# A decoder layer with cross attention and an expert part: the row scatters wait for other events, and the row-number copy moves in between them

## The chip, the cores and the metric

The kernel runs on one core of a Trainium2 chip. The metric is the device time of one execution in microseconds (us); several executions are timed and the median counts. The program has five instruction streams: TensorE (PE, with its weight loads PEld), VectorE (DVE), ScalarE (ACT), GpSimd (POOL) and SyncE (SP). Each runs its own list in order. They meet only through semaphores.

## The reference, cut to what matters

```python
x = _layernorm(x + _L0_attn_ref(x, ...))            # gated linear attention, 32 batches of 128 tokens
x = _layernorm(x + _L0_xattn_ref(x, ctx_1024, ...)) # cross attention, 16 heads, one selected context row
x = _layernorm(x + _L0_ffn_ref(x, ...))             # 16 experts, 4 of them for each token

# cross attention
idx = jnp.argmax(scores, axis=-1)
mem = jnp.take_along_axis(kv, idx[..., None], axis=1)
logits = jnp.einsum('bhld,bmd->bhlm', qh, mk) * scale
attn = jax.nn.softmax(logits, axis=-1)

# experts
topw, topi = jax.lax.top_k(probs, K)                # K = 4
hmid = jax.nn.gelu(x @ w1e + b1e, approximate=False)
out = out + (hmid @ w2e + b2e) * ce[:, None]
```

Each of the 32 batches (128 tokens by 128 features) goes through the cross attention, then its router picks four experts for each token, and four copies of every token's row are written to a list in DRAM (`xs`) that is sorted by expert. The experts then work through that list in tiles of 128 rows.

## The kernel before, in words

There are three parts. The first is the linear attention, in 8 groups of 4 batches. The second is the cross attention with the router, one batch a step, in a software pipeline: at step t the five engines work on batches t+3 down to t-6. The third is the expert part (143 tiles in pairs) and the sum of the four results of a token.

The change is in the second part. `steps` (L243) runs it: steps up to 8 are written out, steps 9 to 28 are a hardware loop of four steps a round, and the last ones are written out again. The order inside a step is written by hand for each engine. What matters here is the following.

- **POOL** (`step`, L614). First `keys(t+1)` (L579): one instruction, L585, that spreads the keys of batch t+1 over four heads into `bd`. It waits for `aux_ready`, which DVE gives with `w` (L1572). Then `scatter(t-6)` (L588): four indirect DMAs (L604), one for each of a token's four experts, that write the rows of `xrow` to `xs`. Last `row_numbers(t-3)` (L607): a small copy (L612) of the row numbers of batch t-3 into `xrow`. It waits until the scatters of batch t-7, which used the same buffer, have landed (`scattered`).
- **PE** (`step`, L848). `greatest(t, j)` (L760), j = 0 to 3, multiplies the queries of four heads with `bd` (L766) and gives `L1_ps` each time. Before j = 0 stand `maxrows` (L774) and `values` (L792) of older batches; `logits`, `front` and the rest stand between the four.
- **DVE** (`step`, L1594). It first waits for `bank_ps`, PE's last matmul of a step, then `count_keys(t+1)` (L1570 and L1572, `w`), and a row of small operations. `maxima(t+1, j)` (L1560, the reduction L1565) takes the maxima of each `greatest` and gives `mx_ready`: j = 0 comes after the statistics of the normalisation (L1639), j = 1 after the router's index, then `normal` (L1537, L1545) writes `xrow` and gives `x2_ready`, then j = 2, and j = 3 ends DVE's step. `normal(t-3)` waits for the same `scattered` count of batch t-7 that the row-number copy waits for.
- **Pacing**. In the steps where `keys` also runs (`paced`, steps 6 to 30, 25 steps and 100 scatters) the second, third and fourth scatter wait for events of the same step: the first maximum, the normalised rows, and the fourth maximum. `pause` adds a semaphore increment, an instruction that only the sequencer executes. The scatters of steps 31 and after are not paced.
- After step 37 POOL issues the expert results (L631) one after another.

Of the kernel before, what the change touches and what calls it, by code (L numbers as in the profile page):

```python
# [8 lines left out]
def build(nc, A, out):  # L9
# [29 lines left out]
    with ExitStack() as ctx:  # L39
# [3 lines left out]
        def sem(name):  # L43
            return ctx.enter_context(nc.semaphore(name))
# [24 lines left out]
        NQ = NH // QD  # L69
# [153 lines left out]
        def s(name):  # L223
            if name not in S:
                S[name] = sem(name)
            return S[name]

        def pause(eng):


            eng.sem_inc(s("waits_over"), 1)
# [26 lines left out]
        def there(i, c):  # L258

            return not isinstance(i, int) or 0 <= c < B  # L260
# [185 lines left out]
        def _(pool):  # L446
# [132 lines left out]
            def keys(i, c):  # L579

                b, p = 4 * i + c, c % 4
                pool.wait_ge(s("klo_ready"), b + 1)
                pool.wait_ge(s("aux_ready"), b + 1)
                free(pool, "L2_ps", NQ * (b - 3))
                pool.tensor_tensor(bd[p][0:TOPS, :, :], src[p][0:TOPS, :].unsqueeze(1).to_broadcast([TOPS, QD, C]),  # L585
                                   bmask[0:TOPS, :].unsqueeze(2).to_broadcast([TOPS, QD, C]), ALU.mult).then_inc(s("bd_ready"), 1)

            def scatter(i, c, paced=False):  # L588

                b, p = 4 * i + c, c % 4  # L590
                pool.wait_ge(s("row_to"), b + 1)
                pool.wait_ge(s("slots_ready"), b + 1)
                pause(pool)
                for r in range(TOP):
                    if paced and r == 1:
                        pool.wait_ge(s("mx_ready"), NQ * (b + 7) + 1)
                        pause(pool)
                    if paced and r == 2:
                        pool.wait_ge(s("x2_ready"), b + 4)
                        pause(pool)  # L600
                    if paced and r == 3:
                        pool.wait_ge(s("mx_ready"), NQ * (b + 7) + NQ)
                        pause(pool)
                    pool.indirect_dma_start(words, bass.IndirectOffsetOnAxis(ap=slots[p][:, r:r + 1], axis=0),  # L604
                                            xrow[p][:, r, 0:RW], None).then_inc(s(f"scattered{p}"), 16)

            def row_numbers(i, c):  # L607

                b, p, q = 4 * i + c, c % 4, i + c // 4
                if not (isinstance(q, int) and q < 1):  # L610
                    pool.wait_ge(s(f"scattered{p}"), 16 * TOP * q)
                pool.tensor_copy(xrow[p][:, :, E:RW].bitcast(U32), results[:, bass.ds(b, 1), :].rearrange("p b k -> p k b")).then_inc(s("row_to"), 1)  # L612

            def step(i, c):  # L614
                if there(i, c + 1):
                    keys(i, c + 1)
                if there(i, c - 6):
                    scatter(i, c - 6, there(i, c + 1))
                if there(i, c - 3):
                    row_numbers(i, c - 3)  # L620

            steps(pool, step)
            scatter(0, B - 1)


# [1297 lines left out]
```

## Time and profile before

| what | value |
|---|---|
| median of 3 runs | 642.93 us (638.56 to 646.12) |
| the profiled execution | 641.17 us, span 639.4 us |
| mean granted TensorE clock | 0.925 |
| busy share of the span | PE 79%, DVE 67%, ACT 60%, POOL 63% |
| scatters L604 | 128, 127.8 us of POOL |
| expert results L631 | 143, 150.4 us of POOL |

Times inside the profile count from the span's start. The profiled execution is 1.8 us longer than its span and 1.8 us shorter than the median. Busy shares are means over stages with different limits. An idle time in square brackets stands before an instruction, and behind the arrow is what ended it by the profile; "issue" means that no event of the profile ended it. The notations `bd<-src,bmask` name what is written and what is read.

### The profile page before, as it was taken

What the parts mean: (1) busy time and instruction counts of PE and PEld (TensorE: products, weight loads), DVE (VectorE), ACT (ScalarE), POOL (GpSimd) and SP (SyncE); (2) the same over time, 40 slices, a digit from 0 to 9 for tenths busy, and PEclk for the clock granted to TensorE, in tenths of its full rate; (3) what the DMA queues carried; (4) which work ended last, traced back from release to release, by engine and by line L of the source; (5) the groups of instructions that cost most, each with busy time, mean ns of one, the idle gap of its engine ahead of it and who ended that gap; (6) DMA issues with size and microseconds to landing.
All of it is one profiled execution on the core that took longest, in us unless ns stands there. A gap on an engine that the chain in (4) does not pass through costs nothing.

```text
span 639.4 us, 16268 instructions
## 1 busy us (share of the span) xinstructions
PE 504.4 (79%) x4226; PEld 400.9 (63%) x4226; DVE 428.6 (67%) x1499; ACT 382.8 (60%) x1067; POOL 404.8 (63%) x495
## 2 busy tenths in 40 slices
PE   4777788778998888887887627888888888884986
PEld 2555556566775666766665416877777777773575
DVE  4868889955878887888877679655545454551155
ACT  3658689725776676776766404655555555552186
POOL 1776755400127676767767767777777777777491
PEclk9879899976989998999989756999999999998899
DMA  6000010011223333333324845433333333321692
GB/s 213 19 18 18 17 44 2 15 35 34 49 64 90 90 94 83 85 94 83 87 66 96 273 142 156 130 95 99 99 89 91 98 94 95 90 67 34 235 341 83
DMA packets 86502, 59.27 MB, mean 93 GB/s; under 512 B 39053, under 2 KB 76947, under 8 KB 86193
## 3 DMA queue, kind: packets, MB, share of 16 engines
q1 hardware_dynamic: 76624, 41.26, 23.2%
q0 software_dynamic: 8672, 16.87, 8.0%
q10 hardware_dynamic: 1152, 0.53, 0.3%
q8 instruction: 22, 0.36, 0.2%
q14 instruction: 32, 0.25, 0.1%
HBM read 32.24 MB, written 23.14 MB: 87 GB/s over the span
## 4 chain that ended last, share of the span: by engine, by line
issue 29%; POOL 18%; PE 14%; DVE 4%; DMA 4%; ACT 2%; POOLq 1%; ACTq 1%; SPq 0%; DVEq 0%
POOL xs L604 8%; POOL ys L631 7%; PE bank L1029 3%; DMA ys<-yout,xin 3%; POOL bd L585 2%; PE bank L1035 2%; PE bank L982 2%; PE bank L992 1%; DMA xs<-xrow,slots 1%; DVE mx L1565 1%; PE bank L766 1%; POOL xrow L612 1%; PE bank L783 1%; ACT yin L1334 1%; PE bank L804 1%
## 5 line engine op out<-in xcount | busy, mean ns | idle before, releaser
L631 POOL DMA_INDIRECT ys<-yout,xin x143 | 150.4, 1052 | 43.8 <-issue 41.1
L604 POOL DMA_INDIRECT xs<-xrow,slots x128 | 127.8, 998 | 66.1 <-issue 55.2
L982 PE MATMUL bank<-xinT,wcur 128*128 128x128 f32 x572 | 83.6, 291 | 31.1 <-issue 26.5
L1289 ACT ACTIVATE hid<-bank,wcur 128x128 f32<-128x128 f32 x286 | 81.6, 368 | 38.9 <-PE bank L992 36.3
L1821 DVE COPY wcur<-wall 128x642 f32 x143 | 66.8, 510 | 54.5 <-DVE yout L1831 54.0
L982 PEld LDWEIGHTS bank<-xinT,wcur 128*128 128x128 f32 x572 | 72.2, 198 | 43.9 <-issue 40.1
L1185 ACT ACTIVATE Ex<-bank 77x512 f32<-77x512 f32 x128 | 71.6, 586 | 24.5 <-PE bank L783 13.3
L1565 DVE TENSOR_REDUCE mx<-bank 128x4 f16<-128x308 f32 x128 | 60.9, 475 | 34.2 <-PE bank L766 31.5
L992 PE MATMUL bank<-wcur,hid 128*128 128x128 f32 x572 | 75.9, 276 | 1.5 <-DVE yout L1831 1.5
L992 PEld LDWEIGHTS bank<-wcur,hid 128*128 128x128 f32 x572 | 70.1, 193 | 1.7 <-issue 1.7
L766 PE MATMUL bank<-bd,qs 97*128 97x308 f16 x128 | 39.8, 311 | 27.8 <-POOL bd L585 24.7
L1831 DVE TENSOR_TENSOR yout<-bank,wcur 128x256 f32<-128x256 f32 x72 | 30.4, 422 | 39.7 <-issue 24.4
L585 POOL TENSOR_TENSOR bd<-src,bmask 101x308 f16<-101x308 f16 x32 | 22.4, 699 | 54.6 <-DVE w L1572 35.4
L1280 ACT ACTIVATE xinT<-bank 128x256 f32<-128x256 f32 x72 | 27.4, 382 | 47.8 <-PE bank L982 39.6
L783 PE MATMUL bank<-qs,bd 101*77 101x128 f16 x512 | 50.2, 226 | 1.2 <-ACT qs L1179 1.2
L766 PEld LDWEIGHTS bank<-bd,qs 97*128 97x128 f16 x128 | 14.2, 111 | 57.5 <-issue 45.3
L783 PEld LDWEIGHTS bank<-qs,bd 101*77 101x77 f16 x512 | 43.2, 121 | 3.4 <-ACT qs L1179 2.4
L792 PE MATMUL bank<-Ex,w 77*32 77x512 f32 x256 | 38.9, 623 | 0.2 <-ACT Ex L1185 0.2
L483 POOL TENSOR_TENSOR dleaf<-N 128x512 f32<-128x512 f32 x8 | 8.3, 1039 | 40.6 <-DVE N L1380 40.6
L971 PE MATMUL bank<-ident,xin 128*128 128x128 f32 x143 | 28.7, 284 | 4.7 <-ACT xinT L1280 2.8
L1029 PE MATMUL bank<-yin,ident 128*128 128x256 f32 x128 | 28.3, 381 | 2.1 <-ACT yin L1334 2.1
L1191 ACT ACTIVATE outT<-bank 128x512 f32<-128x512 f32 x32 | 19.1, 597 | 16.4 <-PE bank L792 16.4
(232 smaller groups left out, 1197.2 us busy)
## 6 DMA issues: line engine op xcount, KB each, us to landing
xin<-xs SPq DMA_DIRECT2D x143, 64.5 KB, 1.9
yin<-ys SPq DMA_DIRECT2D x16, 512.0 KB, 10.8
qs<-qtrip SPq DMA_DIRECT2D x96, 32.0 KB
ys<-yout,xin POOLq DMA_INDIRECT x143, 2.4
xTg<-xT_dram SPq DMA_DIRECT2D x8, 256.0 KB, 2.8
X<-x_dram SPq DMA_DIRECT2D x1, 2048.0 KB, 10.1
x1s<-X SPq DMA_DIRECT2D x32, 64.0 KB
qtrip<-qhl SPq DMA_DIRECT2D x32, 64.0 KB
```

The costliest lines, as they stand in the source:

```text
L604: pool.indirect_dma_start(words, bass.IndirectOffsetOnAxis(ap=slots[p][:, r:r + 1], axis=0), xrow[p][:, r, 0:RW], None).then_inc(s(f"scatt ...
L631: pool.indirect_dma_start(ys, bass.IndirectOffsetOnAxis(ap=xin[d][:, j, E:RW].bitcast(U32), axis=0), yout[d % WR][:, j, :], None, bounds_c ...
L766: pe.matmul(psL1[:, 0:QD * C], qs[p][0:MASK + 1, j, :], bd[p][0:MASK + 1, :, :].rearrange("p h c -> p (h c)"), start=True, stop=True).then ...
L783: mm = pe.matmul(psL2[j % 2][0:C, h * T:(h + 1) * T], bd[p][0:TOPS, h, :], qs[p][0:TOPS, j, :], start=True, stop=True)
L792: mm = pe.matmul(psV[32 * j:32 * j + 32, :], w9[p][:, :], Ex[p % 2][:, j, :], start=True, stop=True)
L982: mm = pe.matmul(psH[d % 2][:, (j * NI + c) * P:(j * NI + c + 1) * P], wcur[d % WR][:, j, c * P:(c + 1) * P], xinT[d % 2][:, j * P:(j + 1) ...
L992: mm = pe.matmul(psY3[d % 2][:, j * E:(j + 1) * E], hid[d % 2][:, j, c, :], wcur[d % WR][:, j, I + c * E:I + (c + 1) * E], start=(c == 0), ...
L1029: mm = pe.matmul(banks[f % SB][:, 0:FB * E].rearrange("p (c e) -> p c e", c=FB), ident[:, :], yin[f % YB][:, :, j * E:(j + 1) * E], start= ...
L1185: act.activation(Ex[p % 2][:, j, :], psL2[j % 2][0:C, :], ACT.Exp).then_inc(s("E_ready"), 1)
L1289: ins = act.activation(hid[d % 2][:, j, c, :], psH[d % 2][:, (j * NI + c) * P:(j * NI + c + 1) * P], ACT.Gelu, bias=wcur[d % WR][:, j, 2 * ...
L1565: dve.tensor_reduce(mx16[p % 2][:, j, 1:1 + QD], psL1[:, 0:QD * C].rearrange("p (h c) -> p h c", c=C), AX.X, ALU.max).then_inc(s("mx_ready ...
L1821: ins = dve.tensor_copy(wcur[d % WR][:, j, :], wrow[:, bass.ds(dve.snap(col[j], min_val=0, max_val=(NE - 1) * WROW), WROW)])
```

## The change

The second scatter now waits for PE's first `greatest` of the step (`L1_ps`) in place of DVE's maximum of it. The third waits for the second maximum in place of `x2_ready`. The fourth waits for the third maximum in place of the fourth. And where there is a scatter, `row_numbers(t-3)` is called inside it, ahead of the third scatter and of its wait, also in the steps that are not paced.

```diff
-            def scatter(i, c, paced=False):
+            def scatter(i, c, paced=False, between=None):
...
                 for r in range(TOP):
                     if paced and r == 1:
-                        pool.wait_ge(s("mx_ready"), NQ * (b + 7) + 1)
+                        pool.wait_ge(s("L1_ps"), NQ * (b + 7) + 1)
                         pause(pool)
+                    if r == 2 and between is not None:
+                        between(i, c + 3)
                     if paced and r == 2:
-                        pool.wait_ge(s("x2_ready"), b + 4)
+                        pool.wait_ge(s("mx_ready"), NQ * (b + 7) + 2)
                         pause(pool)
                     if paced and r == 3:
-                        pool.wait_ge(s("mx_ready"), NQ * (b + 7) + NQ)
+                        pool.wait_ge(s("mx_ready"), NQ * (b + 7) + 3)
                         pause(pool)
...
                 if there(i, c - 6):
-                    scatter(i, c - 6, there(i, c + 1))
-                if there(i, c - 3):
+                    scatter(i, c - 6, there(i, c + 1), row_numbers if there(i, c - 3) else None)
+                elif there(i, c - 3):
                     row_numbers(i, c - 3)
```

POOL's list at one step inside the hardware loop, before. `bd` is the spread of the keys, `xs<-xrow,slots` a scatter, `xrow<-results` the row-number copy.

```order
L585 TENSOR_TENSOR bd<-src,bmask 101x308 [waits L2_ps,aux_ready,klo_ready]
L604 DMA xs<-xrow,slots 13000704x1 [waits row_to,slots_ready]
L596 ISA
L604 DMA xs<-xrow,slots 13000704x1 [waits mx_ready]
L604 DMA xs<-xrow,slots 13000704x1 [waits x2_ready]
L602 REGISTER_ALU
L604 DMA xs<-xrow,slots 13000704x1 [waits mx_ready]
L612 ISA [waits scattered1]
L612 COPY xrow<-results 128x4
```

The same step in the changed kernel (its L606 and L614 are L604 and L612 of before):

```order
L585 TENSOR_TENSOR bd<-src,bmask 101x308 [waits L2_ps,aux_ready,klo_ready]
L606 DMA xs<-xrow,slots 13000704x1 [waits row_to,slots_ready]
L596 ISA
L606 DMA xs<-xrow,slots 13000704x1 [waits L1_ps]
L614 ISA [waits scattered1]
L614 COPY xrow<-results 128x4
L601 REGISTER_ALU
L606 DMA xs<-xrow,slots 13000704x1 [waits mx_ready]
L604 REGISTER_ALU
L606 DMA xs<-xrow,slots 13000704x1 [waits mx_ready]
```

The copy with its wait has moved from behind the fourth scatter to behind the second, and the three waits have other sources. The fourth scatter is now the last instruction ahead of the next step's `bd`. In the steps that are not paced POOL's list of the changed kernel reads:

```order
L606 DMA xs<-xrow,slots 13000704x1 [waits row_to,slots_ready]
L606 DMA xs<-xrow,slots 13000704x1
L614 COPY xrow<-results 128x4 [waits scattered0]
L606 DMA xs<-xrow,slots 13000704x1 x2
```

There the last two scatters stand behind the copy's wait for landed rows; before, all four stood ahead of it. The lists of the other engines are the same.

## Rows read from the trace of the kernel before

**Rows 1.** Busy time and granted clock: no scatters, with scatters, one at the lower clock

```profile
core 0: us, PE busy (x) PEld busy (x) DVE busy (x) ACT busy (x) POOL busy (x), PEclk, DMA share, GB/s
162.00:183.00 21.00, 19.90 (x204) 15.64 (x201) 18.25 (x85) 17.10 (x54) 2.50 (x6) 1.00 0.24 57
193.00:246.00 53.00, 44.70 (x456) 34.42 (x456) 44.07 (x224) 36.93 (x112) 37.65 (x47) 1.00 0.34 92
...
249.00:252.00 3.00, 3.00 (x27) 2.94 (x27) 1.77 (x6) 1.32 (x6) 1.64 (x2) 0.75 0.22 62
```

**Rows 2.** Instructions of line L585 from 183 us on; waits from 193 to 342 us

```profile
L585 POOL TENSOR_TENSOR bd<-src,bmask x25: 696/698/703, 183.1 to 349.3; 101x308 f16<-101x308 f16 x25
...
PE bank L766 <- POOL bd L585: 22.4, 22, 1.1
```

**Rows 3.** POOL in order of time, two steps: start, duration, instruction

```profile
246.41 0.70 POOL L585 TENSOR_TENSOR bd<-src,bmask 101x308 f16<-101x308 f16 x1
...
254.64 0.70 POOL L585 TENSOR_TENSOR bd<-src,bmask 101x308 f16<-101x308 f16 x1
255.50 1.02 POOL L604 DMA_INDIRECT xs<-xrow,slots  x1 [0.17 <-issue]
257.22 0.97 POOL L604 DMA_INDIRECT xs<-xrow,slots  x1 [0.69 <-issue]
258.64 0.97 POOL L604 DMA_INDIRECT xs<-xrow,slots  x1 [0.45 <-issue]
260.28 0.97 POOL L604 DMA_INDIRECT xs<-xrow,slots  x1 [0.67 <-issue]
261.25 0.20 POOL L612 COPY xrow<-results 128x4 uint32 x1
261.41 0.70 POOL L585 TENSOR_TENSOR bd<-src,bmask 101x308 f16<-101x308 f16 x1
```

**Rows 4.** DVE and PE beside them, same step, in order of time

```profile
256.92 0.46 DVE L1565 TENSOR_REDUCE mx<-bank 128x4 f16<-128x308 f32 x1
...
257.29 0.54 DVE L1545 TENSOR_SCALAR xrow<-r,mv,rs 128x512 f32<-128x512 f32 x1
...
258.04 0.48 DVE L1565 TENSOR_REDUCE mx<-bank 128x4 f16<-128x308 f32 x1
...
258.99 0.48 DVE L1565 TENSOR_REDUCE mx<-bank 128x4 f16<-128x308 f32 x1
...
259.67 0.37 DVE L1570 TENSOR_SCALAR src<-bank,thr,mult 5x77 f16<-5x77 f32 x1 [0.20 <-PE bank L895]
...
260.06 0.23 DVE L1572 TENSOR_SCALAR w<-mv,bank 77x9 f32<-77x9 f32 x1
...
262.24 0.30 PE L766 MATMUL bank<-bd,qs 97*128 97x308 f16 x1 [1.00 <-POOL bd L585]
...
262.67 0.48 DVE L1565 TENSOR_REDUCE mx<-bank 128x4 f16<-128x308 f32 x1 [0.85 <-PE bank L766]
```

**Rows 5.** `w` and `bd` ahead of the first scatter; `bd` after and around long steps

```profile
176.92 0.23 DVE L1572 TENSOR_SCALAR w<-mv,bank 77x9 f32<-77x9 f32 x1
...
177.28 0.70 POOL L585 TENSOR_TENSOR bd<-src,bmask 101x308 f16<-101x308 f16 x1 [4.88 <-issue]
...
192.80 0.70 POOL L585 TENSOR_TENSOR bd<-src,bmask 101x308 f16<-101x308 f16 x1
...
321.55 0.70 POOL L585 TENSOR_TENSOR bd<-src,bmask 101x308 f16<-101x308 f16 x1
...
329.70 0.70 POOL L585 TENSOR_TENSOR bd<-src,bmask 101x308 f16<-101x308 f16 x1
```

**Rows 6.** DVE and POOL in the first steps without pacing

```profile
360.50 0.55 DVE L1545 TENSOR_SCALAR xrow<-r,mv,rs 128x512 f32<-128x512 f32 x1 [4.49 <-DMA xs<-xrow,slots]
...
360.72 0.37 POOL L612 COPY xrow<-results 128x4 uint32<-128x4 uint32 x1
```

**Rows 7.** POOL's expert results, 403 to 585 us: busy, mean ns, idle before

```profile
L631 POOL DMA_INDIRECT ys<-yout,xin x135 | 142.3, 1054 | 41.2 <-issue 38.8 <-DVE yout L1831 2.4
```

## The prediction

> **What bounds the kernel now.** I read the busy times by stretch first, then the waits, then POOL, DVE and PE side by side through one step. In the stretch with scatters no engine is full: of 53 us PE is busy 44.7, DVE 44.1, POOL 37.7 [rows 1]. So the steps are bound by a chain that goes through several engines, and the waits name one link: of the matmuls L766 from 193 to 342 us, 22 waited for `bd`, 22.4 us in all [rows 2], about 1.0 us in each step. The reader is to see in the step from 254.64 to 261.41 why `bd` is late. Its input `w` is done at 260.06 + 0.23 = 260.29 [rows 4]. Ahead of the first scatter, `w` ended at 176.92 + 0.23 = 177.15 and `bd` began at 177.28, 0.13 later [rows 5]. So `bd` could begin at 260.42. It begins at 261.41 [rows 3], 0.99 later, since the fourth scatter (260.28 to 261.25) and the row-number copy stand ahead of it.
>
> What starts the scatters? The profile writes "issue" before them, which could be read as a fixed cost. Laid beside DVE's rows it is not: the fourth maximum ends at 258.99 + 0.48 = 259.47 and the fourth scatter begins at 260.28, 0.81 later; `xrow` ends at 257.29 + 0.54 = 257.83 and the third begins at 258.64, 0.81 later [rows 3, 4]. The distance is the same, so each wait does bind, and a released scatter costs 0.81 us until it starts. The loop is then: fourth maximum, 0.81, fourth scatter 0.97, copy (`bd` begins 0.16 after it), `bd` 0.70, L766, first maximum (262.67, which is 1.26 after `bd`'s start), and DVE's order to the next fourth maximum. `bd` begins 1.94 us after the fourth maximum, where 0.82 (to the end of `w`) and 0.13 would do: 0.99 us can be won in a step.
>
> **The change part by part.** I count from `bd`'s start B (254.64 in [rows 3]); DVE's rows keep their distance from B as long as `bd` leads the loop.
>
> - First scatter: 0.86 to 1.88, unchanged.
> - Second scatter. Its release moves from the first maximum to the matmul before it. L766 begins 0.83 after B and takes 0.30 (262.24 against 261.41) [rows 3, 4], so the release lets it start at 1.13 + 0.81 = 1.94, beside the end of the first at 1.88. What is not shown is the shortest gap between two scatters when the wait behind is long over. Bounds: 0.31 from the 135 expert DMAs, half of which stand behind a wait and a pause (41.2 / 135 [rows 7]), and 0.45, the shortest gap inside a paced step [rows 3]; nothing suggests less than the one, and the other was itself a binding wait. I take 0.31, the row of the same instruction with its wait over. Start 2.19, end 3.16.
> - Row-number copy: 3.16 to 3.36 by its 0.20. Its wait for landed rows is free in paced steps: DVE's `xrow` waits for the same count and starts, without idle time, at 257.29, 2.65 after B [rows 4]. `xrow` runs until 3.19, though, and where a copy began inside an `xrow` it took 0.37 and ended at 361.09, 0.04 after it (360.50 + 0.55) [rows 6]. Here that adds at most 0.07. What is queued behind the copy is the third and fourth scatter, and behind them the next `bd`. It leaves the place ahead of `bd`, where it cost 0.16.
> - Third scatter. The second maximum ends 2.74 after B (256.92 + 0.46), plus 0.81 is 3.55; the copy's end plus 0.17, the gap that the first scatter shows behind a compute instruction, is 3.53. Start 3.55, end 4.52.
> - Fourth scatter. The third maximum ends 3.88 after B, plus 0.81 is 4.69; the third scatter's end plus 0.31 is 4.83. Start 4.83, end 5.80. `bd` can follow at once, as the copy does now (260.28 + 0.97 = 261.25). With 0.45 gaps POOL's turn would be 6.08.
> - The other limits of a step. `w` ends 5.65 after B, plus 0.13 is 5.78. PE waited 1.00 of 6.77 for `bd`: 5.77 without. DVE waited 0.85 for L766 ahead of the first maximum: 5.92 without it. So the gain of 0.99 meets DVE, POOL and the `w` chain within 0.15 us of each other, and what is late next is DVE's own list. The steps ahead of the first scatter run about 5.7 to 5.8 long (183.1 less 177.28 is 5.8 [rows 2, 5]) at full clock. I take 5.90 for a step.
>
> The sum, against the profiled execution. From the first to the last of 25 `bd` are 166.2 us, 24 steps [rows 2]. Three are long: 192.80 less 183.1 is 9.7, 254.64 less 246.41 is 8.23, 329.70 less 321.55 is 8.15 [rows 3, 5]. The other 21 are 140.1 us, 6.67 each. They gain 21 x 0.77 = 16.2. The long ones gain 0.99 each by the same two instructions, 3.0. Between 249 and 252 us the granted clock was 0.75, a mean of full clock and the lower level, 1.2 GHz [rows 1]; such a step costs 8.23 less 6.67, about 1.5 more. Two of them fall in the middle of the loop, after steps in which PE stood 1 us for `bd`. Less idle may leave them out or not: 0 to 3 us, I take 1.5. At the end something is given back: in the first unpaced step `xrow` waits 4.49 us for rows to land [rows 6], behind the loading of the expert weights, so what the last two paced steps win (2 x 0.77) is mostly waited off there; and two scatters now stand behind the copy that waits for the same landing, which I price at one more 0.97 at worst, 0.5 taken. Loss 2.0. The expert part runs at POOL's pace of 1.36 us a tile, 1054 ns and 0.31 [rows 7], starts after the last scatter, and just shifts. Sum: 16.2 + 3.0 + 1.5 - 2.0 = 18.7 us. From 641.2 that is 622.5; the median of the runs is 1.8 above this execution, so 624.
>
> One rule speaks against the change. The row: the second scatter ran from 257.22 to 258.19 across `xrow` (257.29 to 257.83), and neither got longer, 0.97 and 0.54 [rows 3, 4]. The Trainium skill, "SBUF — State Buffer", section "Who interferes with whom", says that VectorE and GpSimd share a pair of ports as an exclusive lock in some modes of `tensor_scalar`, and that whoever is second blocks until the first is done, which holds up the writing of descriptors too. The trace bears it out for the copy [rows 6], not for the scatters; what it would cost is the fourth rival.
>
> **The rivals.**
>
> *The gaps stay.* If a wait with its pause costs 0.45 even when it is over, POOL's turn is 6.08 or more and may reach 6.2 with the register steps beside it. The gain per step is 0.53: 21 x 0.53 + 3.0 + 1.5 - 2.0 = 13.6, so 629. For it: no gap under 0.45 is seen in the loop. Against: each of those was tied to a release.
>
> *The end gives more back.* In unpaced steps the copy waits for landed rows ahead of two scatters. If each landing there is as late as the one that `xrow` waited 4.49 for, three more such steps lose about 2.4 each, 7 in all: 631. Against: POOL had idle time of its own there.
>
> *The removed wait is not the bound.* If PE or DVE is held by another event just behind `bd`, the wait only changes its name and the time stays at 642. For it: busy times of 5.6 us or more in a 6.67 us step on both. Against: steps of 5.8 us with no scatters at PE 19.9 busy of 21 [rows 1].
>
> *A lock between DVE and POOL.* The second scatter would run from 2.19 to 3.16. If `xrow`, due at 2.65, had to wait until it ends, each step would lose 0.51, 12 us in all: 636. Against: the two ran side by side in [rows 3, 4].
>
> *Slower: the clock.* The mechanism is that TensorE gets the lower clock in most steps, because work falls differently in time. Its place is the loop, its price 8.23 less 0.99, or 7.24 for a step: 24 x 7.24 = 174 against 166 now, 651 in all. It decides from some 14 low steps on (18.7 / 1.34). Against: clock 1.00 from 162 to 183 us, where PE was the busiest [rows 1].
>
> **How the numbers follow.** Forecast 0.62 (own range 618 to 630), the gaps 0.14, the end 0.08, the lock 0.03, no change 0.08, slower 0.05. A measurement of this kernel can tell 1%, about 6.4 us, from no change. Faster by over 1% is 0.62 + 0.14 + 0.08 + 0.03 = 0.87, within 1% 0.08, slower by over 1% 0.05. The range of 616 to 634 holds the first three but for their tails; the low end is a step at 5.78 with both clock dips gone.
>
> **What would show it right or wrong.** Right: `bd` every 5.8 to 6.0 us, beginning 0.13 after `w` or right at the fourth scatter's end; L766 hardly waiting for `bd`; the copy at 3.2 after B; gaps of 0.31 ahead of the second and fourth scatter. Gaps of 0.45 speak for the first rival, a wait of L766 or of a maximum for another name for the third, idle before copies after the last `bd` for the second. The forecast is wrong if `xrow` starts later than 2.65 after B, or if granted clocks of 0.5 come in more than the three places of now.

## The result, and the profile after

| what | before | changed |
|---|---|---|
| median, 10 runs each | 640.46 us (638.02 to 646.12) | 619.73 us (617.37 to 620.92) |
| the profiled execution | 641.17 us, span 639.4 | 621.65 us, span 619.9 |
| first to last of 25 `bd` | 166.2 us | 147.7 us |
| from the last `bd` to the end of the span | 290.1 us | 288.5 us |

The ratio is 0.9666, its 95% interval 0.9637 to 0.9695: the changed kernel is 3.3% faster. The span is 19.5 us shorter, and 18.4 of that lies between the first and the last `bd`.

The busy times by stretch, first without scatters, then with them; the second window starts and ends inside the loop of steps. It answers to [rows 1].

```profile
core 0: us, PE busy (x) PEld busy (x) DVE busy (x) ACT busy (x) POOL busy (x), PEclk, DMA share, GB/s
162.00:183.00 21.00, 20.42 (x209) 16.25 (x209) 17.93 (x82) 16.96 (x54) 2.50 (x6) 1.00 0.24 57
231.00:312.00 81.00, 76.69 (x780) 59.28 (x781) 75.80 (x382) 62.61 (x191) 65.72 (x82) 1.00 0.36 99
```

PE is busy for 76.69 of 81 us where it was busy for 44.70 of 53, and DVE for 75.80 of 81 where it had 44.07 of 53. From 193 to 329 us the granted clock is 1.00 as well, where the kernel before has 0.97. The loop is now close to both of their lists.

The `bd` line and the waits between 183 and 332 us, which answer to [rows 2] (L768 is L766 of before; a wait has us in all, times, longest):

```profile
L585 POOL TENSOR_TENSOR bd<-src,bmask x25: 693/694/712, 183.7 to 331.4; 101x308 f16<-101x308 f16 x25
...
PE bank L768 <- POOL bd L585: 5.5, 18, 0.5
...
PE bank L768 <- DMA qs<-qtrip: 2.5, 3, 1.2
POOL bd L585 <- DVE w L1574: 2.3, 11, 0.2
```

The wait of PE for `bd` has gone from 22.4 us to 5.5. Two new names stand there: `bd` waits 11 times for `w`, and three times the first matmul waits for the queries' transfer. POOL's turn is still close: in six of the 24 steps `bd` begins 0.02 to 0.03 after the end of the fourth scatter.

POOL in order, one step, and the next `bd`. It answers to [rows 3].

```profile
284.04 0.69 POOL L585 TENSOR_TENSOR bd<-src,bmask 101x308 f16<-101x308 f16 x1 [0.21 <-DVE w L1574]
284.89 1.01 POOL L606 DMA_INDIRECT xs<-xrow,slots  x1 [0.16 <-issue]
286.20 0.96 POOL L606 DMA_INDIRECT xs<-xrow,slots  x1 [0.30 <-PE bank L768]
287.16 0.26 POOL L614 COPY xrow<-results 128x4 uint32 x1
287.58 0.98 POOL L606 DMA_INDIRECT xs<-xrow,slots  x1 [0.16 <-issue]
288.87 0.96 POOL L606 DMA_INDIRECT xs<-xrow,slots  x1 [0.30 <-DVE mx L1567]
290.04 0.69 POOL L585 TENSOR_TENSOR bd<-src,bmask 101x308 f16<-101x308 f16 x1 [0.21 <-DVE w L1574]
```

Less 284.04 the scatters start at 0.85, 2.16, 3.54 and 4.83 and the copy at 3.12. The next `bd` comes at 6.00, though POOL was done at 288.87 + 0.96 = 289.83. DVE beside it, from the second maximum to `w` ([rows 4]):

```profile
286.28 0.46 DVE L1567 TENSOR_REDUCE mx<-bank 128x4 f16<-128x308 f32 x1
286.66 0.73 DVE L1547 TENSOR_SCALAR xrow<-r,mv,rs 128x512 f32<-128x512 f32 x1
...
287.44 0.47 DVE L1567 TENSOR_REDUCE mx<-bank 128x4 f16<-128x308 f32 x1
...
288.39 0.48 DVE L1567 TENSOR_REDUCE mx<-bank 128x4 f16<-128x308 f32 x1
289.05 0.37 DVE L1572 TENSOR_SCALAR src<-bank,thr,mult 5x77 f16<-5x77 f32 x1 [0.18 <-PE bank L897]
289.44 0.36 DVE L1574 TENSOR_SCALAR w<-mv,bank 77x9 f32<-77x9 f32 x1
```

Less 284.04 the second, third and fourth maximum begin at 2.24, 3.40 and 4.35. Those are nearly the figures of [rows 4] (2.28, 3.40 and 4.35), but that step stands at another place in the loop's round of four, and the four places differ by up to 0.1. The same step of the kernel before, from `bd` at 294.82:

```profile
297.07 0.46 DVE L1565 TENSOR_REDUCE mx<-bank 128x4 f16<-128x308 f32 x1
297.45 0.54 DVE L1545 TENSOR_SCALAR xrow<-r,mv,rs 128x512 f32<-128x512 f32 x1
298.11 0.48 DVE L1565 TENSOR_REDUCE mx<-bank 128x4 f16<-128x308 f32 x1
299.03 0.48 DVE L1565 TENSOR_REDUCE mx<-bank 128x4 f16<-128x308 f32 x1
...
300.13 0.23 DVE L1572 TENSOR_SCALAR w<-mv,bank 77x9 f32<-77x9 f32 x1
```

There they begin at 2.25, 3.29 and 4.21. Two instructions have become longer: `xrow` takes 0.73 for 0.54, `w` 0.36 for 0.23. Behind the longer `xrow` the third maximum is 0.11 later and the fourth 0.14, and `w` begins 0.09 later, at 5.40 for 5.31. `w` ends at 289.80, 5.76 after `bd` (5.54 before, 5.65 forecast), and the next `bd` begins 0.24 after that end (forecast 0.13). 5.76 + 0.24 is the step of 6.00. At the other places the sizes differ: at one `w` takes 0.42 and `bd` follows 0.14 later (steps of 5.96), and at one neither is lengthened and `bd` follows the fourth scatter (5.92).

The ledger between first and last `bd`: the first long step is 8.64 for 9.73 (-1.1), the two later long ones are gone (8.23 and 8.15, less 6.67 each: -3.0), and 23 steps of 6.05 stand for 6.67 (-14.3). Most of the 23 are 5.91 to 6.02; three in a row are 6.29, 6.94 and 6.45, where PE waited for the queries' transfer, in the second of them:

```profile
224.62 0.30 PE L768 MATMUL bank<-bd,qs 97*128 97x308 f16 x1 [1.16 <-DMA qs<-qtrip]
```

After the last `bd`, POOL in the steps without pacing, the copies that wait and the largest idle times:

```profile
342.00 0.19 POOL L614 COPY xrow<-results 128x4 uint32<-128x4 uint32 x1 [2.28 <-DMA xs<-xrow,slots]
...
347.89 0.19 POOL L614 COPY xrow<-results 128x4 uint32<-128x4 uint32 x1 [0.63 <-DMA xs<-xrow,slots]
...
358.18 0.95 POOL L606 DMA_INDIRECT xs<-xrow,slots  x1 [1.60 <-issue]
...
361.20 0.96 POOL L606 DMA_INDIRECT xs<-xrow,slots  x1 [2.07 <-issue]
```

The copies do stand for landed rows, 2.28 and 0.63 us with two scatters behind each. But from the last `bd` (331.44) to the last scatter (381.28) are 49.8 us, where before they were 50.1 (349.26 to 399.39): in this execution nothing was given back. This stretch is not the same in each execution. e12 below, the same kernel, has 49.9, and e4 and e5, whose unpaced steps are the same too, have 50.8 and 51.7.

### The profile page after: what moved, and what is told of

It reads as the page before. It is cut to its first block, busy times and chain, and to the rows that moved or that the text cites. A ratio compares the mean times of both kernels' runs of the same rounds, so it can differ in the third digit from the quotient of the medians.

```text
span 619.9 us, 16288 instructions
## 1 busy us (share of the span) xinstructions
PE 502.7 (81%) x4226; PEld 398.6 (64%) x4226; DVE 428.0 (69%) x1499; ACT 382.3 (62%) x1067; POOL 405.1 (65%) x495
## 4 chain that ended last, share of the span: by engine, by line
issue 21%; PE 21%; POOL 12%; DVE 7%; DMA 6%; SPq 2%; ACT 2%; POOLq 1%; ACTq 1%; DVEq 0%
POOL ys L633 8%; PE bank L1031 3%; PE bank L785 2%; PE bank L984 2%; POOL xs L606 2%; PE bank L768 2%; PE bank L1037 2%; DMA ys<-yout,xin 2%; POOL bd L585 2%; PE bank L994 2%; DMA xs<-xrow,slots 2%; DVE mx L1567 2%; DMA qtrip<-qhl 1%; PE bank L806 1%; SPq L349 1%
## 5 line engine op out<-in xcount | busy, mean ns | idle before, releaser
L606 POOL DMA_INDIRECT xs<-xrow,slots x128 | 128.6, 1005 | 39.0 <-issue 25.6
L585 POOL TENSOR_TENSOR bd<-src,bmask 101x308 f16<-101x308 f16 x32 | 22.3, 698 | 58.2 <-DVE w L1574 37.8
L785 PE MATMUL bank<-qs,bd 101*77 101x128 f16 x512 | 48.8, 222 | 1.2 <-ACT qs L1181 1.2
L768 PE MATMUL bank<-bd,qs 97*128 97x308 f16 x128 | 39.2, 306 | 11.9 <-POOL bd L585 6.2
L785 PEld LDWEIGHTS bank<-qs,bd 101*77 101x77 f16 x512 | 41.8, 118 | 3.4 <-ACT qs L1181 2.4
L768 PEld LDWEIGHTS bank<-bd,qs 97*128 97x128 f16 x128 | 13.9, 109 | 42.0 <-issue 32.7
```

What stands on the lines that cost most here:

```text
L768: pe.matmul(psL1[:, 0:QD * C], qs[p][0:MASK + 1, j, :], bd[p][0:MASK + 1, :, :].rearrange("p h c -> p (h c)"), start=True, stop=True).then ...
L785: mm = pe.matmul(psL2[j % 2][0:C, h * T:(h + 1) * T], bd[p][0:TOPS, h, :], qs[p][0:TOPS, j, :], start=True, stop=True)
```

## The experiments

Ratios are against the kernel before, run beside them on the same chip (medians 639.67 for the first four, 641.11 for the next four, 642.6 for the last four). Line numbers are those of each run's own kernel; e2 and e3 have those of the kernel before. An experiment's "loop" is the time from its first to its last `bd`.

**1. One part of the change at a time.** Theory: the waits carry the gain, and the copy alone is worth 0.16 us a step.

```diff
# e1_copy_only, against the changed kernel: the waits of before
-                        pool.wait_ge(s("L1_ps"), NQ * (b + 7) + 1)
+                        pool.wait_ge(s("mx_ready"), NQ * (b + 7) + 1)
...
-                        pool.wait_ge(s("mx_ready"), NQ * (b + 7) + 2)
+                        pool.wait_ge(s("x2_ready"), b + 4)
...
-                        pool.wait_ge(s("mx_ready"), NQ * (b + 7) + 3)
+                        pool.wait_ge(s("mx_ready"), NQ * (b + 7) + NQ)
```

> Only the row-number copy moves, to between the second and third scatter; all three waits as before. Theory (each wait binds, a released scatter starts 0.81 us later): the fourth scatter still starts 0.81 after the fourth maximum, and only the 0.16 us that the copy stood ahead of bd goes: bd 1.78 after the fourth maximum in place of 1.94, 24 x 0.16 = 4 us, ratio to before 0.994. Rival (POOL's own issue gaps bind, so that any work taken out of POOL's list counts in full, and the moved copy hides in a gap of 0.45): the same 4 us, but the fourth scatter's distance from the maximum would no longer be 0.81. Rival (the copy behind the second scatter is what frees the step): most of the 20.7 us.

Measured 641.65 us, ratio 1.0025 (0.9986 to 1.0063). The ordinary steps did become shorter, 6.50 to 6.67, and `bd` began 1.79 after the fourth maximum. But three steps of 8.1 to 8.3 us stand in the loop where there were two. One of them lies between 224.41 and 232.66:

```profile
227.00:230.00 3.00, 3.00 (x26) 2.96 (x26) 1.66 (x5) 1.40 (x7) 1.75 (x3) 0.70 0.22 58
```

The granted clock of 0.70 is a mix of 2.4 and 1.2 GHz. The third such step, 1.6 us, and a last step of 7.19 took back most of what the rest had won, so the loop is 165.8 us for 166.2. From the last `bd` to the last scatter it took 53.2 us for 50.1. The ratio of 0.994 that was expected lies outside the interval: the step came out as forecast, the time did not. What the edit is worth by itself can't be measured in the total.

```diff
# e2_waits_only, against the changed kernel: the copy behind the fourth scatter
-                    scatter(i, c - 6, there(i, c + 1), row_numbers if there(i, c - 3) else None)
-                elif there(i, c - 3):
+                    scatter(i, c - 6, there(i, c + 1))
+                if there(i, c - 3):
```

> The three waits of the changed kernel, the copy left behind the fourth scatter. Theory: scatters at the places of the changed kernel, the fourth ends 5.8 after bd's start, the copy and its 0.16 follow, so the step is at least 5.96, where the changed kernel has 5.97 by another limit: 0 to 3 us slower than the changed kernel, 620 to 623, ratio to before 0.968 to 0.973. Rival (the copy matters as much as the waits): 626 or more.

Measured 620.36 us, ratio 0.9703 (0.9657 to 0.9748), a loop of 148.7 us with steps of 5.9 to 6.2 and one of 7.32. So the three waits are the change. The place of the copy adds nothing that the measurement can tell: e4, on the same chip and with the copy moved, is at 620.61. `bd` begins right at the end of the copy here, but in most steps `w` ended 0.24 before, so by the distance seen in the changed kernel it would not have let `bd` begin earlier.

```diff
# e3_fourth_only, against the kernel before: one number
-                        pool.wait_ge(s("mx_ready"), NQ * (b + 7) + NQ)
+                        pool.wait_ge(s("mx_ready"), NQ * (b + 7) + 3)
```

> Only the fourth scatter's wait changes, to the third maximum. Theory: the third scatter still waits for xrow and runs from 4.00 to 4.97 after bd's start, the fourth follows at the gap of 0.31, 5.28 to 6.25, and bd begins 0.16 after that at 6.41, against 6.67 now: 21 x 0.26 and up to 1 us for each of three long steps, 6 to 8 us, 633 to 635, ratio 0.988 to 0.991. Rival (the fourth wait alone held bd): most of the 20.7 us, 622 or less.

Measured 631.04 us, ratio 0.9864 (0.9815 to 0.9913). That is 2 to 4 us better than expected. The ordinary steps are mostly 6.28 to 6.46, as POOL's sum said. The profiled execution was the slowest of the five, at 636.51 and a mean granted clock of 0.911 (the others 0.922 to 0.934), and shows five steps of 7.4 to 7.5 us. Its windows over the loop and over one such step:

```profile
193.00:343.00 150.00, 134.19 (x1279) 103.30 (x1277) 126.54 (x638) 104.44 (x312) 108.52 (x137) 0.94 0.33 88
...
198.00:201.00 3.00, 2.99 (x18) 2.94 (x19) 1.95 (x10) 1.53 (x5) 1.93 (x2) 0.50 0.24 62
```

In that step PE ran at 1.2 GHz for 3 us. One wait moved by one maximum gives about 40% of the whole gain.

**2. Are the new waits needed at all?** Theory: they are over before POOL comes to them. Rival: without them the scatters fall where they disturb DVE.

```diff
# e4_no_pacing, against the changed kernel
-                    scatter(i, c - 6, there(i, c + 1), row_numbers if there(i, c - 3) else None)
+                    scatter(i, c - 6, False, row_numbers if there(i, c - 3) else None)
```

> The changed kernel with none of the three waits; the copy stays between the second and third scatter. Theory (in the changed kernel POOL's gaps of 0.31 already place the second and the fourth scatter, and the third by its copy within 0.02 us): no change against the changed kernel, 618 to 621.5. Rival (pacing keeps descriptor writing away from DVE's operations, and without it w and xrow, 0.23 and 0.54 alone, get longer in every step as they did in part of the steps, to 0.45 and 0.73): 2 to 5 us slower than the changed kernel.

Measured 620.61 us, ratio 0.9719 (0.9672 to 0.9766). POOL's step, same view as above:

```profile
269.37 0.69 POOL L585 TENSOR_TENSOR bd<-src,bmask 101x308 f16<-101x308 f16 x1 [0.21 <-DVE w L1574]
270.22 1.01 POOL L606 DMA_INDIRECT xs<-xrow,slots  x1 [0.16 <-issue]
271.53 0.95 POOL L606 DMA_INDIRECT xs<-xrow,slots  x1 [0.30 <-issue]
272.48 0.27 POOL L614 COPY xrow<-results 128x4 uint32 x1
272.91 0.98 POOL L606 DMA_INDIRECT xs<-xrow,slots  x1 [0.16 <-issue]
274.20 0.96 POOL L606 DMA_INDIRECT xs<-xrow,slots  x1 [0.30 <-issue]
275.37 0.69 POOL L585 TENSOR_TENSOR bd<-src,bmask 101x308 f16<-101x308 f16 x1 [0.21 <-DVE w L1574]
```

The scatters start 0.85, 2.16, 3.54 and 4.83 after `bd`, to the hundredth where they start in the step shown above. So in that step none of the three waits binds. At one place of the round the third does: there the changed kernel's third scatter starts at 3.60, 0.81 to 0.82 after the second maximum, and e4's at 3.55. That buys or costs nothing in the total. No step of e4 waited for the queries' transfer, and its loop is 146.4 us.

**3. Does a pause cost 0.30 or 0.45, and does the order of steps follow from it?** Theory: release plus 0.81 starts a scatter; with its wait long over it takes 0.30. Here the second one gets its old wait back.

```diff
# e5_second_by_maximum, against the changed kernel
-                        pool.wait_ge(s("L1_ps"), NQ * (b + 7) + 1)
+                        pool.wait_ge(s("mx_ready"), NQ * (b + 7) + 1)
```

> The changed kernel, but the second scatter waits for the first maximum again. Theory: it starts 2.58 after bd's start, as before, and 0.08 before xrow, so xrow is 0.54 again (0.65 to 0.73 where the scatter began 0.45 to 0.55 before it); POOL's list is longer: copy 3.55, third scatter 3.9, fourth 5.2 to 6.15, and bd begins right at 6.15 in place of 6.0; w runs before the fourth scatter is 0.4 old and is 0.23 again. 24 x 0.15, 3 to 5 us slower than the changed kernel, 623 to 625. Rival (the lock between POOL and DVE is what sets the 6.0, so a second scatter clear of xrow pays for itself): 620 or less.

Measured 624.52 us, ratio 0.9736 (0.9684 to 0.9788); steps of 6.15.

```profile
254.52 0.96 POOL L606 DMA_INDIRECT xs<-xrow,slots  x1 [0.68 <-issue]
...
257.13 0.96 POOL L606 DMA_INDIRECT xs<-xrow,slots  x1 [0.30 <-issue]
258.12 0.71 POOL L585 TENSOR_TENSOR bd<-src,bmask 101x308 f16<-101x308 f16 x1
```

`bd` follows right at the end of the fourth scatter: here POOL's turn is the bound again. The same kernel shows a second effect, on DVE: the lengthened instructions are back at their old size (min/median/max in ns over the steps). First e5, where a row of the step above stands ahead of them:

```profile
254.60 0.54 DVE L1547 TENSOR_SCALAR xrow<-r,mv,rs 128x512 f32<-128x512 f32 x1
...
L1547 DVE TENSOR_SCALAR xrow<-r,mv,rs x24: 531/535/539, 186.8 to 327.9; 128x512 f32<-128x512 f32 x24
...
L1574 DVE TENSOR_SCALAR w<-mv,bank x24: 232/234/302, 190.0 to 330.5; 77x9 f32<-77x9 f32 x24
```

Then the changed kernel:

```profile
L1574 DVE TENSOR_SCALAR w<-mv,bank x25: 232/352/474, 183.3 to 330.8; 77x9 f32<-77x9 f32 x25
...
L1547 DVE TENSOR_SCALAR xrow<-r,mv,rs x24: 531/635/734, 188.1 to 328.2; 128x512 f32<-128x512 f32 x24
```

In e5 the second scatter begins at 254.52, 0.08 ahead of `xrow` at 254.60, and `xrow` stays at 0.54. In the changed kernel it begins about 0.46 ahead (286.20 against 286.66) and `xrow` takes 0.73. e5 moves the copy too, though, out of `xrow`, which it meets in the changed kernel. e2 tells the two apart, since its copy stands behind the fourth scatter. Two of its steps, POOL and DVE:

```profile
285.04 1.09 POOL L604 DMA_INDIRECT xs<-xrow,slots  x1 [0.30 <-PE bank L766]
285.47 0.54 DVE L1545 TENSOR_SCALAR xrow<-r,mv,rs 128x512 f32<-128x512 f32 x1
...
297.07 0.97 POOL L604 DMA_INDIRECT xs<-xrow,slots  x1 [0.30 <-PE bank L766]
297.53 0.73 DVE L1545 TENSOR_SCALAR xrow<-r,mv,rs 128x512 f32<-128x512 f32 x1
```

In the second of them `xrow` starts 0.46 after the scatter and is 0.73 long with no copy near, so the scatter does it. In the first it starts 0.43 after, keeps its 0.54, and the scatter takes 1.09.

**4. The copy one place earlier, paced and not.** Theory: with the copy out of the way of the third scatter `w` or `xrow` is free; rival: it then waits for landed rows.

```diff
# e6_copy_after_first, against the changed kernel
                 for r in range(TOP):
+                    if r == 1 and between is not None:
+                        between(i, c + 3)
                     if paced and r == 1:
...
-                    if r == 2 and between is not None:
-                        between(i, c + 3)
# e7_first_and_no_pacing: as e6, and scatter(i, c - 6, False, ...)
```

> The changed kernel with the row-number copy one place earlier, between the first and second scatter. Theory: the copy no longer meets xrow (0.26 to 0.33 beside it, 0.20 alone) and costs POOL 0.05 (0.20 + 0.16 in place of a gap of 0.31) wherever it stands between two scatters; second scatter at 2.23, third at 3.55 by its maximum, so the step stays within 0.1 of 6.0: 617 to 621. If the landed rows that the copy waits for come later than 1.9 after bd's start, POOL stands there in every step: 625 or more. In the unpaced steps three scatters then stand behind the wait for landed rows: up to 1 us more each.

> As the run with the copy after the first scatter, and no pacing. Theory: third scatter at 3.5, fourth at 4.78 to 5.75; POOL's turn is 5.75, and the step is what the end of w (5.65 to 5.8 with the lengthened w) and 0.14 give: 5.85 to 6.0, 615.5 to 620.5. Rival (the lengthened xrow and w move with the scatters, so no place is free of them and the step stays 6.0): 619 to 621.

Measured 627.83 us, ratio 0.9799 (0.9736 to 0.9862), and 625.69 us, 0.9764 (0.9703 to 0.9825). Both theories missed. For e6 it is the case that the expectation named: the copy waits for landed rows, but in single steps only (three waits of 0.30 to 0.46, steps of 6.6 to 6.9). e7 fell outside its rival's range too; one such wait and steps of 6.53 and 6.59 stand in its loop. Most of the loss is behind the last `bd`, in e6:

```profile
341.93 0.19 POOL L614 COPY xrow<-results 128x4 uint32<-128x4 uint32 x1 [3.49 <-DMA xs<-xrow,slots]
...
349.08 0.19 POOL L614 COPY xrow<-results 128x4 uint32<-128x4 uint32 x1 [1.89 <-DMA xs<-xrow,slots]
```

Three scatters stand behind each, and from the last `bd` to the last scatter it takes 54.3 us (53.3 in e7) for 49.8 to 51.7 with the order of the changed kernel. So the end can give something back, by the mechanism of my second rival. How much of it is the copy's wait is not isolated: e1, e3 and e9 have 53.2, 52.7 and 53.1 there, e3 and e9 with the old order.

**5. Do the low-clock steps hang on PE's idle time?** Theory: they come because PE stands about 1 us in each step for `bd`. The kernel before, with work that fills that time; its result is overwritten by the next real matmul of the bank.

```diff
# e9_filled_wait, against the kernel before, in PE's step ahead of greatest(i, c, 0)
+                    if there(i, c - 6):
+                        for _ in range(5):
+                            pe.matmul(psL1[:, 0:P], ident[:, :], ident[:, :], start=True, stop=True)
```

> The kernel before with five extra matmuls (identity by identity, into the bank that the next matmul overwrites) ahead of the first score matmul, where PE stands 1.0 us for bd. They fit in that wait (0.15 us each), so no step gets longer by them. Theory (the steps of 8.2 us at the lower clock come of PE's idle time in each step): granted clock 1.00 through the whole loop and none of the two or three long steps behind the first, 2 to 5 us faster than before, 635 to 638. Rival (the dips have another cause and were missing in the changed kernel by chance): the same two or three long steps, 638.5 to 641.

Measured 644.10 us, ratio 1.0049 (1.0022 to 1.0076).

```profile
193.00:350.00 157.00, 154.75 (x1534) 125.09 (x1532) 128.66 (x652) 106.84 (x318) 110.34 (x139) 1.00 0.31 86
```

The clock is 1.00 over the loop behind the first step, and there no step is longer than 6.95. But each step is 6.80 for 6.67, and the first is 10.99 for 9.73: the five matmuls take 1.38 us, not 5 x 0.15, and run past the arrival of `bd`.

```profile
284.12 1.38 PE L859 MATMUL bank<-ident 128*128 128x128 f32 x10
```

The expected 2 to 5 us did not come: what the clock gave back went into the longer steps. On the cause it speaks for the theory: with PE's idle time filled the low clock in the loop is gone in the one execution that was traced, and the ten times lie within 2.7 us (642.81 to 645.55), where the kernel before beside them spreads over 7.0.

**6. Can what is left be won?** e8 undoes the copy's place in the steps without pacing alone. e10 puts `w` ahead of the mask rows, so that no scatter lies over it. e11 also moves `normal` (`xrow`) behind the index's one-hots and drops the waits. e12 is the changed kernel again, beside them.

```diff
# e8_old_order_at_the_end, against the changed kernel
-                    scatter(i, c - 6, there(i, c + 1), row_numbers if there(i, c - 3) else None)
-                elif there(i, c - 3):
+                    scatter(i, c - 6, there(i, c + 1), row_numbers if there(i, c + 1) else None)
+                if there(i, c - 3) and not (there(i, c - 6) and there(i, c + 1)):
# e10_w_first: L1572 and L1574 change places; aux_ready is given with the second
```

> The changed kernel, but in the steps that are not paced the copy stays behind the fourth scatter, as before. In the changed kernel POOL stands 2.28 and 0.63 us before such copies with two scatters behind them. Theory (POOL has idle time of its own later in these steps, waiting for slots, and absorbs it): no difference, within 1.5 us of the changed kernel run beside it. Rival (the end gives back what the loop won): 2 to 5 us faster than the changed kernel.

> The changed kernel with the two operations of DVE's key count in the other order: w (L1574, reads and writes SBUF) ahead of the mask rows (L1572, reads PSUM), the semaphore on the second. Theory (an operation between SBUF and SBUF that is running when a scatter is 0.45 to 0.9 old waits for it; one that reads PSUM does not): w then starts 0.2 after the fourth scatter and is 0.23 in every step in place of 0.33 on average, the mask rows stay 0.37, bd begins up to 0.13 earlier: 1 to 3 us faster than the changed kernel. Rival (any DVE operation beside the end of a scatter gets longer): the mask rows grow in place of w, no gain.

> As the run before, no pacing, and xrow moved behind the one-hots of the router (0.2 later in DVE's list). Theory: xrow starts 0.67 after the second scatter, where it was 0.53 to 0.54 long, so neither it nor w is held; POOL's turn of 5.75 and the chain over w (5.65 + 0.14) leave steps of 5.8: 22 x 0.2, 3 to 5 us faster than the changed kernel. Rival (PE needs xrow for its transpose, and 0.2 later there delays the batch's last matmul and w by as much): no gain.

> The changed kernel itself, beside the three others, so that differences of under 1% are read on one chip: 618 to 621.

| kernel | us | ratio (95%) | first to last `bd` | ordinary step |
|---|---|---|---|---|
| e8 | 619.16 | 0.9651 (0.9614 to 0.9687) | 147.1 | as changed |
| e10 | 620.30 | 0.9655 (0.9621 to 0.9689) | 147.4 | 5.85 to 6.04 |
| e11 | 619.52 | 0.9646 (0.9614 to 0.9677) | 145.8 | 5.82 to 6.09 |
| e12 | 619.30 | 0.9643 (0.9612 to 0.9674) | 146.8 | as changed |

e8 against e12 shows that the order at the end is worth nothing that can be measured. e10 and e11 missed their theories, both of which promised a gain. In e10 `w` and the mask rows read:

```profile
L1572 DVE TENSOR_SCALAR w<-mv,bank x24: 232/233/421, 190.4 to 329.0; 77x9 f32<-77x9 f32 x24
L1574 DVE TENSOR_SCALAR src<-bank,thr,mult x24: 371/371/373, 190.6 to 329.3; 5x77 f16<-5x77 f32 x24
```

`w` is back at 0.23, the mask rows, which read PSUM, are not lengthened in their turn, and most ordinary steps became up to 0.1 shorter, 5.88 to 5.95, and then end at POOL's turn: `bd` begins 0.03 after the fourth scatter. But four steps of 6.4 to 6.7 us stand in that loop, and no time is won in all. Two of them carry a wait for the queries' transfer (1.8 us together); that all four come from it was not isolated. e12 has one of 6.53. No version beats the changed kernel by more than the measurement can tell.

## Why the prediction held, and where its terms were off

- **The time: 624 forecast, 619.73 measured.** The profiled executions agree better, 622.5 forecast and 621.65 measured. The rest is sampling: the kernel before was profiled 1.8 us under the median of its first three runs, which the prediction added, and the changed one 1.9 us over its median.
- **The chain (`bd` late behind the fourth scatter and the copy): held.** e3 and e2 take it apart, e1 has `bd` 1.79 after the fourth maximum (1.78 was expected), and e5 brings POOL's turn back as the bound by one wait.
- **0.81 from release to start, 0.31 with the wait over: held.** The four scatters and the copy were forecast 0.86, 2.19, 3.55, 4.83 and 3.16 after `bd`; they are at 0.85, 2.16, 3.54, 4.83 and 3.12. The first rival, gaps of 0.45, is out.
- **The step of 5.90: mis-sized, 6.05 measured (6.00 in most).** The term is the `w` chain, 5.78 forecast, and it is 6.00 in the step shown. The assumption that DVE's rows keep their distance from `bd` failed. Against the kernel before at the same place `w` begins 0.09 later, behind the lengthened `xrow`, and runs 0.13 longer under the fourth scatter; in e5, where neither is lengthened, `w` ends at 5.55 there, as before. From the end of `w` to `bd` are then 0.24 us, not the 0.13 that I took from a `bd` with an idle POOL [rows 5]; elsewhere in the loop it is 0.14 to 0.24 where POOL is free. I took 5.90 from DVE's limit of 5.92, which was not what bound. The rest, 0.05, is the steps that waited for the queries' transfer, which the sum had at nothing; they come and go between executions (none in e4). In the sum this is 21 x 0.15 = 3.2 us too much (16.2 forecast, 13.0 measured).
- **"The trace bears it out for the copy, not for the scatters": wrong in part.** I read one pair, a scatter at 257.22 and `xrow` at 257.29. e5, e2 and the changed kernel show that it was a matter of 0.4 us in the offset. So the fourth rival was partly true: `xrow` gained up to 0.20, and up to 0.16 of it reached the fourth maximum. Its price of 0.51 a step was too high, since only about 0.2 us of the scatter's 0.96 holds `xrow`. The mark that I gave for a failure, `xrow` later than 2.65 after `bd`, is too coarse for this: in the step shown it begins at 2.62 and is longer, not later, and the step in four that passes the mark, at 2.71, did so before (2.72).
- **The clock dips, 1.5 taken of 0 to 3: mis-sized, 3.0 measured.** Both dips are gone, 8.23 and 8.15 less 6.67 each. With the first long step the three were forecast to give 3.0 + 1.5 = 4.5 and gave 1.1 + (8.23 + 8.15 - 2 x 6.05) = 5.4. e9 shows that filling PE's idle time removes them. But less idle time alone doesn't mean fewer: e1 and e3, where it is only partly gone, show three and five of them.
- **The end, a loss of 2.0: mis-sized, a gain of 1.7.** The copies wait as I said, but POOL has idle time behind them (1.60 and 2.07 here, 2.40 and 2.04 before), and it takes the waits in. The last scatter is as far behind the last `bd` as it was, 0.3 us nearer. The other 1.4 us lie in the expert part, which no edit touches and which takes 237.1 to 240.8 us from the last scatter to the end in the kept traces: that part is luck. With the same unpaced steps e5 lost 1.6 us before the last scatter, so the forecast loss is within what single executions show; e8 says that it is none in the medians.
- **No change, slower by the clock: out.** The granted clock is 1.00 from 193 to 329 us.

The errors cancel in part, which is luck: forecast were 16.2 + 4.5 - 2.0 = 18.7, measured 13.0 + 5.4 + 1.7, less 0.6 that the stretch ahead of the first `bd` took longer, 19.5.

The Trainium skill, "SBUF — State Buffer", section "Who interferes with whom", says that between GpSimd and a VectorE instruction in a two-port mode whoever issues first holds the shared ports for the whole instruction and the other is fully blocked. That the first one wins agrees with the two steps of e2. That it holds for the whole instruction doesn't: `xrow` started 0.46 into a scatter of 0.96 and ended at 287.39, where a full block would have held it until 287.16 and ended it near 287.70. The copy agrees in part: begun inside `xrow`, it takes 0.26 for 0.20 and ends with it, 287.42 against 287.39, but its own 0.20 does not come behind that end. The section also says that an instruction with at most one SBUF input, outside the two-port modes, doesn't contend. The mask rows, which read PSUM, agree: 0.371 to 0.373 in all 24 steps of e10, nearly all of them with a scatter over them.

What stays open: why the low-clock steps fall on just those steps, why the gap from `w` to `bd` is 0.14 in one step and 0.24 in another, and why e10 and e11 gain nothing in the total from their shorter ordinary steps.

## What to carry to other kernels

When a wait is put in to space out DMA issues, measure the distance from its release to the start of the DMA and set it beside the distance without it; here 0.81 against 0.30, so a wait that looks harmless holds the queue even when its event is early enough by the order. Make such a wait depend on an event at least that much ahead of the place where the DMA should start, and look at what stands behind the last one on the same engine. Lay a step beside the same step of the other kernel: in an unrolled round neighbouring steps can differ by as much as the effect. Idle time of TensorE can cost twice, since low-clock steps may follow from it, and an edit that shortens every step a little can lose all of it to one more such step, so read the granted clock before a small gain is believed or written off.

## What the runs showed of the hardware that was not expected

- An indirect DMA on GpSimd and a VectorE instruction hold each other up, but only at some offsets. Over the kept traces an `xrow` (128x512, fp32, SBUF to SBUF) that starts 0.43 to 0.6 us after a scatter and is held ends 1.17 to 1.22 after the scatter's start whatever the offset: 0.45 + 0.73, 0.48 + 0.70, 0.54 + 0.65, 0.60 + 0.59. `w` (77x9) ends 0.91 to 0.95 after it: 0.45 + 0.48, 0.57 + 0.36. So each is held until some 0.65 to 0.7 us into the scatter. The other way round, where `xrow` started 0.37 to 0.47 after the scatter and kept its 0.54, the scatter took 1.02 to 1.12 for 0.96 and ended 0.11 to 0.13 after `xrow` did. With less than 0.35 or more than 0.7 between their starts neither changed by more than 0.04. A lock that whoever comes first takes, and that the scatter holds for about 0.2 us in its middle, fits this; what the scatter does in that time no trace shows.
- Five filler matmuls a step (154.75 us of PE busy in 157) kept the granted clock at 1.00 in the loop behind its first step, where the same kernel without them had stretches at a mix of 2.4 and 1.2 GHz, as the one of 0.75 in [rows 1].
- Three paced scatters and none (changed kernel and e4) give the same starts to 0.01 us in the step shown: a wait and its sequencer instruction cost nothing when the event is 0.84 us old or more, as the three are here (the second maximum ends at 286.74, the third scatter starts at 287.58).
